# A six-stage Perceiver-and-experts kernel: VectorE work of the recurrence moved, capped expert layer's rows added in memory, last layer's rows stored weighted

## The diff under test

In the state-space stage the product `delta * xc` goes from VectorE to GpSimd, ScalarE copies it to PSUM, and the term `Dp * xc` becomes a matmul with a diagonal matrix. In both expert layers the router works in two halves of 8 tiles, keeps its logits in PSUM, runs most of the shared expert's products (all of them in the last layer), and stores the scores beside the normed rows, so that a gathered row (320 numbers instead of 256) carries its weights; the block's outcome is weighted as it leaves PSUM. Buffers for 16 blocks replace those for 8, so the loops have half as many rounds. In the capped layer the weighted rows are added in memory, in turn to one of three tables, and the combine part reads three tables in place of six rows a token. In the last layer the stores by slot and the 128 gathers stay; VectorE only adds.

```diff
@@ state-space stage
-        xcp = sb("xcp", [P, NCH, NB, LP])
+        xcp = sb("xcp", [P, 2, NB, LP])
+        dx = sb("dx", [P, GT])
+        ddiag = sb("ddiag", [P, NCH, P])
...
+                    if nq == 0:
+                        pe.wait_ge(sem("ddiag"), NCH)
+                        pe.matmul(psy[:, k % 2, :], ddiag[:, c, :], xc[:, g % 2, c, :], start=True, stop=False)
...
+                    elif name == "I":
+                        a.wait_ge(sem("dx"), k + 1)
+                        if k >= 2:
+                            a.wait_ge(sem("scan"), NQ * (k - 1))
+                        a.activation(pdx[:, k % 2, :], dx[:, :], ACT.Copy).then_inc(sem("pdx"), 1)
...
+                    q.tensor_tensor(dx[:, :], delta[:, c, :], xc[:, g % 2, c, :], ALU.mult).then_inc(sem("dx"), 1)
...
-                    v.tensor_tensor(pdx[:, k % 2, :], delta[:, c, :], pdx[:, k % 2, :], ALU.mult).then_inc(sem("dx"), 1)
...
-                    v.scalar_tensor_tensor(psy[:, k % 2, :], xc[:, g % 2, c, :], Dp[:, c:c + 1], psy[:, k % 2, :], ALU.mult, ALU.add
-                                           ).then_inc(sem("y"), 1)
@@ expert layers
-    R = 8
+    R, XR = 16, 4
+    FIRST, SECOND = (3, 8) if capped else (2, 4)
...
-                    with sp.Fori(0, NT // 2) as p:
-                        for u in range(2):
-                            sp.wait_ge(rs("xs_ready", u), p + 1)
-                            sp.dma_start(xn.rearrange("(t p) d -> t p d", p=P)[2 * p + u], ln.xs[:, u, :]).then_inc(rs("xs_stored", u), 16)
+                    for t in range(NT):
+                        sp.wait_ge(rs("xr"), t + 1)
+                        sp.dma_start(xn[P * t:P * t + P, 0:D], xr[:, t % XR, :]).then_inc(rs("xr_stored", t % XR), 16)
+                    if capped:
+                        for j in range(R):
+                            expert_weights(sp, j, j)
...
+                    sp.dma_start(xn[:, D:D + E].rearrange("(t p) e -> p t e", p=P), sc[:, :, :]).then_inc(rs("scores_stored"), 16)
...
+                    for m in range(FIRST, SECOND):
+                        units(m)
...
-            xb = x.sb("xb", [P, R, D])
+            xb = x.sb("xb", [P, R, D + E])
...
-                        g.indirect_dma_start(out=y, out_offset=bass.IndirectOffsetOnAxis(ap=dest[:, b:b + 1], axis=0), in_=yb[:, j, :],
-                                             in_offset=None, bounds_check=T * K - 1, oob_is_err=False).then_inc(xs("y_stored", j), 16)
+                        if n:
+                            g.wait_ge(xs("y_added", s), 16 * n)
+                        g.indirect_dma_start(out=totals[s], out_offset=bass.IndirectOffsetOnAxis(ap=dest[:, b:b + 1], axis=0), in_=yb[:, b % R, :],
+                                             in_offset=None, compute_op=ALU.add).then_inc(xs("y_added", s), 16)
...
+                        if not capped:
+                            b = v.value_load(ebrow[0:1, bass.ds(b, 1)], min_val=0, max_val=E - 1)
+                            v.wait_ge(xs("y_stored", j), 16 * p)
                         v.wait_ge(xs("y_done", u), used(p, j) + 1)
-                        v.tensor_copy(yb[:, j, :], psyy[u][:, 0:D]).then_inc(xs("yb", u), 1)
+                        v.tensor_scalar(yb[:, j, :], psyy[u][:, 0:D], xb[:, j, bass.ds(b + D, 1)], None, ALU.mult).then_inc(xs("yb", u), 1)
@@ combine
-            RB = 3
-            yg = c.sb("yg", [P, RB, K, D])
+            RB = 4
+            yg = c.sb("yg", [P, NG, NSUM, 4, D]) if capped else c.sb("yg", [P, RB, K, D])
...
-                            ins = v.scalar_tensor_tensor(xt, yg[:, u, k, :], wts[:, t, k:k + 1], xt, ALU.mult, ALU.add)
+                                ins = v.tensor_tensor(X[:, t, :], X[:, t, :], yg[:, u, k, :], ALU.add)
...
+                        for s in range(NSUM):
+                            v.tensor_tensor(xg, xg, yg[:, g, s, :, :], ALU.add).then_inc(cs("summed"), 1)
```

More of the change, by code:

```diff
@@ L44 @@
 HB0 = 64
-SLOTS0 = E * CAP0
 NB1 = T * K1 // P + E
-SLOTS1 = NB1 * P
+NSUM = 3
 HK = 16
@@ L247, in stage_mla @@
         oT = sb("oT", [P, 2, 8, P])
-        NCL = 16
-        clear = sb("clear", [P, T * K0 * D // (P * NCL)])
-        y_clear = d["y0"].rearrange("(n p r) d -> n p (r d)", n=NCL, p=P)
+        NCL = 2
+        clear = sb("clear", [P, (T + P) * D // (P * NCL)])
+        y_clear = [d[f"y{layer}{n}"].rearrange("t d -> (t d)").rearrange("(m p f) -> m p f", m=NCL, p=P)[m]
+                   for layer in range(1) for n in range(NSUM) for m in range(NCL)]
         psk = ps("psk", [P, 4, 512])
@@ L417, in _ @@
             def _(sp):
-                for n in range(NCL):
-                    if n < NT - 3:
-                        sp.wait_ge(sem("x_added"), n + 1)
+                for n in range(len(y_clear)):
+                    sp.wait_ge(sem("x_added"), n + 1)
                     sp.dma_start(y_clear[n], clear[:, :]).then_inc(sem("y_clear"), 16)
-                sp.wait_ge(sem("y_clear"), 16 * NCL)
+                sp.wait_ge(sem("y_clear"), 16 * len(y_clear))
             @block.gpsimd
@@ L982, in _ @@
                         v.tensor_scalar(cdiag[:, c, k, :], ident[:, :], convw[:, c, k:k + 1], None, ALU.mult).then_inc(sem("cdiag"), 1)
+                for c in range(NCH):
+                    v.tensor_scalar(ddiag[:, c, :], ident[:, :], Dp[:, c:c + 1], None, ALU.mult).then_inc(sem("ddiag"), 1)
                 v.wait_ge(sem("A_exp"), 1)
@@ L1056, in stage_moe @@
     NSB = len(SBW)
-    xn, y = d[f"xn{layer}"], d[f"y{layer}"]
-    R = 8
+    xn = d[f"xn{layer}"]
+    totals = [d[f"y{layer}{n}"] for n in range(NSUM)] if capped else None
+    y = None if capped else d["y1"]
+    R, XR = 16, 4
+    UNITS = NSB * NG
+    FIRST, SECOND = (3, 8) if capped else (2, 4)
     with st.ctx:
+        tok, dest = sb("tok", [P, NB_], U32), sb("dest", [P, NB_], U32)
+        ebrow = sb("ebrow", [1, NB_], U32)
+        gslot = None if capped else sb("gslot", [P, NT, K], U32)
+        ws13, ws2 = sb("ws13", [P, KD, 2, SI]), sb("ws2", [P, NSB, D])
@@ L1070, in stage_moe, with expert_weights @@
-        oh = sb("oh", [P, NT, K, E], BF16)
-        slotf = sb("slotf", [P, NT, K])
+        w13 = sb("w13", [P, R, KD, sum(CW)]) if capped else None
+        w2 = sb("w2", [P, R, NHB, D]) if capped else None
+        x = Stage(nc, f"m{layer}x")
+        xs = x.sem
         r = Stage(nc, f"m{layer}r")
         rs = r.sem
+        def expert_weights(sp, b, j):
+            sp.dma_start(w13[:, j].rearrange("p k i -> p (k i)"), d[f"m{layer}_w13"][bass.ds(b, 1)].rearrange("o p n -> (o p) n")).then_inc(xs("w", j), 16)
+            if capped:
+                sp.dma_start(w2[:, j, 0, :], d[f"m{layer}_w2"][bass.ds(b, 1), 0:P].rearrange("o p d -> (o p) d")).then_inc(xs("w", j), 16)
+                sp.dma_start(w2[HB0:HB0 + I0B, j, 1, :], d[f"m{layer}_w2"][bass.ds(b, 1), P:I0].rearrange("o p d -> (o p) d")).then_inc(xs("w", j), 16)
@@ new lines, in shared_products, with shared_silu @@
+        def shared_products(pe, m, gate, up):
+            g, n = m // NSB, m % NSB
+            for k2, out in enumerate((gate, up)):
+                for k in range(KD):
+                    mm = pe.matmul(out[0:SBW[n]], ws13[:, k, k2, P * n:P * n + SBW[n]], xnT[:, k, GT * g:GT * g + GT],
+                                   start=(k == 0), stop=(k == KD - 1))
+            mm.then_inc(rs("gu"), 1)
+        def shared_silu(a, m, gate):
+            a.wait_ge(rs("gu"), m + 1)
+            if m >= 2:
+                a.wait_ge(rs("hs"), m - 1)
+            w = SBW[m % NSB]
+            a.activation(sgs[0:w, m % 2, :], gate[0:w], ACT.Silu).then_inc(rs("sgs"), 1)
@@ L1096, in stage_moe @@
             top, topi, topf = r.sb("top", [P, NT, 8]), r.sb("topi", [P, NT, 8], U32), r.sb("topf", [P, NT, 8])
-            pr = r.sb("pr", [P, NT, K, E])
+            pr = r.sb("pr", [P, HN, K, E])
             ltrib, onesb = r.sb("ltrib", [P, P], BF16), r.sb("onesb", [P, P], BF16)
             before = r.sb("before", [P, NT + 1, E])
-            sloti = r.sb("sloti", [P, 2, NT, K], I32)
+            if not capped:
+                sloti = r.sb("sloti", [P, 2, NT, K], I32)
+                nb = r.sb("nb", [P, 4, E])
+                nbi = r.sb("nbi", [P, 2, E], I32)
+                ebc = r.sb("ebc", [P, 2])
+                gt8, gs = r.sb("gt8", [P, NT, NGR, 8]), r.sb("gs", [P, NT, NGR])
+                gm = r.sb("gm", [P, NT, NGR])
             place = r.sb("place", [P, 2, NT, K])
+            slotv = r.sb("slotv", [P, 2, NB_])
             HQ = 16
@@ L1104, in stage_moe @@
             atb = r.sb("atb", [P, HQ, NA], F16)
[L1105 to L1109, removed]
+            psT = [r.ps(f"psT{n}", [P, 512]) for n in range(2)]
             psl = r.ps("psl", [P, NT, E])
@@ L1113, in stage_moe, with gate_up @@
             table = psc[:, 0:8, :].rearrange("p t e -> p (t e)")[:, 0:NA]
+            def gate_up(m):
+                if m != FIRST:
+                    q = (psl, pst)[m % 2]
```

(171 more changed lines are left out.)

355 lines of the change are left out of this document (147 added, 208 removed).

## The program it belongs to

```python
# state-space layer, per channel d and state n
h[l] = exp(delta * A) * h[l-1] + delta * B * xc
y = einsum('bldn,bln->bld', hs, C) + Dp * xc
out = (y * silu(z)) @ W_out.T

# capped layer: 64 experts, 6 per token, at most 128 tokens each
weights = softmax(x @ gate_w.T)[top 6]
y[tok] += w * w2[e] @ (silu(w1[e] @ x) * (w3[e] @ x))   # slots >= 128 dropped
y += shared expert of width 352

# last layer: 64 experts, 8 per token, no cap, group-limited routing
weights = 2.5 * s / (sum of the 8 chosen s + 1e-20), s = sigmoid(x @ w_router)
y[tok] += w * expert(x); y += shared expert of width 128
```

## Where the time went without the edit

| | before |
|---|---|
| median of 3 runs | 2609.09 us |
| profiled execution: time, span | 2602.93 us, 2601.3 us |
| granted TensorE clock, mean | 0.869 |
| busy: TensorE matmul, VectorE, GpSimd, ScalarE | 1960.5, 1615.3, 1186.4, 1051.0 us |
| capped layer: router, blocks, combine | about 899 to 1008, 1008 to 1237, 1237 to 1334 us |
| last layer: blocks, combine | about 2017 to 2411, 2411 to 2601 us |
| moved by DMA | 274.39 MB |

### Its profile

One profiled execution on the slowest core, in us unless ns is written; L12 is line 12 of the kernel. 1 busy time (PEld: TensorE's weight loads), 2 busy tenths in 40 slices (PEclk: granted clock), 3 DMA queues, 4 the chain that ended last, 5 costly groups with the idle time before them and its releaser, 6 DMA issues. The chain is left out here.

```text
span 2601.3 us, 40021 instructions
## 1 busy us (share of the span) xinstructions
PE 1960.5 (75%) x11306; PEld 1333.7 (51%) x11307; DVE 1615.3 (62%) x3487; ACT 1051.0 (40%) x3039; POOL 1186.4 (46%) x983
## 2 busy tenths in 40 slices
PE   5799958887886547888867999788635799998310
PEld 5378823242422234666436888576522688786100
DVE  6599729999999765223765777455579233332633
ACT  1477546757474135333025777423215222222000
POOL 1487506666666402555003555355300554442774
PEclk9699979999999956899968999899855899999655
DMA  7212221303030004665331111000040788899332
GB/s 216 71 66 77 89 86 75 130 1 131 0 131 0 27 30 139 190 210 157 120 92 37 34 30 34 27 1 1 25 150 1 245 279 275 270 260 215 100 116 82
DMA packets 163388, 274.39 MB, mean 105 GB/s; under 512 B 28674, under 2 KB 95340, under 8 KB 163061
## 3 DMA queue, kind: packets, MB, share of 16 engines
q1 hardware_dynamic: 108788, 186.31, 22.5%
q0 software_dynamic: 24320, 58.81, 8.6%
q10 hardware_dynamic: 30144, 27.62, 3.1%
HBM read 223.03 MB, written 56.90 MB: 108 GB/s over the span
## 5 line engine op out<-in xcount | busy, mean ns | idle before, releaser
L965 POOL TENSOR_TENSOR b_h<-b_h,b_bcb 128x1024 f32<-128x1024 f32 x128 | 302.0, 2359 | 182.7 <-DVE b_h L1007 181.8
L833 PE MATMUL b_psy<-b_h,ident 128*128 128x512 f32 x512 | 262.3, 639 | 101.8 <-POOL b_h L965 101.6
L1398 POOL DMA_INDIRECT m1x_xb<-scratch_xn,m_tok x192 | 181.9, 948 | 341.4 <-issue 281.5
L1007 DVE TENSOR_TENSOR_SCAN b_h<-b_dA,b_pbx 128x1024 f32<-128x1024 f32 x128 | 292.6, 2286 | 4.4
L833 PEld LDWEIGHTS b_psy<-b_h,ident 128*128 128x128 f32 x512 | 92.9, 196 | 256.1 <-POOL b_h L965 151.3
L1496 DVE TENSOR_TENSOR m1x_hT<-m1x_sg,m1x_psh 128x128 f32<-128x128 f32 x192 | 55.3, 288 | 267.6 <-issue 142.3
L1436 PE MATMUL m1x_psh<-m1x_xe,m1x_w 128*128 128x128 f32 x1536 | 210.4, 281 | 10.2 <-DMA m1x_w<-in_m_w 9.8
L934 ACT ACTIVATE b_dA<-b_delta,b_A 128x504 f32<-128x504 f32 x256 | 167.5, 706 | 109.2 <-DVE b_h L1007 100.9
L1436 PEld LDWEIGHTS m1x_psh<-m1x_xe,m1x_w 128*128 128x128 f32 x1536 | 191.0, 195 | 15.3 <-issue 8.6
L1760 POOL TENSOR_TENSOR x_s<-x_s,x_rs 128x1024 f32<-128x1024 f32 x64 | 121.3, 1895 | 133.2 <-DVE x_rs L1927 133.1
L1461 ACT ACTIVATE m1x_xe<-m1x_psx 128x256 f32<-128x256 f32 x192 | 73.8, 384 | 266.4 <-DVE m1x_yb L1506 250.1
(11 more groups left out here) (419 smaller groups left out, 4667.1 us busy)
## 6 DMA issues: line engine op xcount, KB each, us to landing
m1x_w<-in_m_w SPq DMA_DIRECT2D x192, 256.0 KB
b_bcb<-scratch_bc_rows SPq DMA_DIRECT2D x64, 512.0 KB, 4.7
scratch_y<-m1x_yb ACTq DMA_DIRECT2D x192, 128.0 KB
m0x_w<-in_m_w SPq DMA_DIRECT2D x64, 368.0 KB
scratch_y<-a_clear SPq DMA_DIRECT2D x16, 768.0 KB
m0c_yg<-scratch_y SPq DMA_DIRECT2D x16, 768.0 KB, 4.5
a_c<-in_ctxT SPq DMA_DIRECT2D x16, 512.0 KB, 3.6
m0x_w<-in_m_w SPq DMA_DIRECT2D x64, 128.0 KB
```

Of the source, the lines that this page charges most:

```text
L833: mm = pe.matmul(psy[:, k % 2, :], ident[:, :], h[:, u % HB, j, :], start=(nq == 0 and j == 0), stop=(nq == NQ - 1 and j == CQ - 1))
L965: q.tensor_tensor(hs, hs, bcb[:, 1, CQ * nq:CQ * nq + CQ], ALU.mult).then_inc(sem("hc"), 1)
L1007: v.tensor_tensor_scan(h[:, u % HB].rearrange("p j n -> p (j n)"), dA[:, u % DB].rearrange("p j n -> p (j n)"), pbx[:, :, :].rearrange("p ...
L1398: g.indirect_dma_start(out=xb[:, j, :], out_offset=None, in_=xn, in_offset=bass.IndirectOffsetOnAxis(ap=tok[:, b:b + 1], axis=0)).then_inc ...
```

## Timing with the edit

New time over old: 1.0178, so slower.

The change made the kernel slower: 2655.54 us, the median of 8 runs (2649.66 to 2657.93), against 2608.55 us for the kernel before (8 runs), a ratio of 1.0178 with a 95% interval of 1.0164 to 1.0192. The profiled execution has a span of 2651.1 us, 49.8 us more than the 2601.3 us of before.

What follows compares the result with a forecast made beforehand. Stages do not overlap, so each was costed by its slowest engine. Gains of 20 + 18 + 12 + 5 + 50 + 5 + 5 = 115 us, some perhaps lost to larger transfers, gave 2500 us, range 2455 to 2560.

Steps and rivals of the forecast that it cites:

- the register load: Last layer's blocks: with rows a quarter wider, it eats most of what fewer loop rounds give; 5 us gained.
- the costing of these blocks by their slowest engine: Last layer's blocks: stages do not overlap, so the slowest engine sets the cost; TensorE 96% busy, DMA at 0.89.
- The state-space layer: VectorE, busy 487 of 560 us, loses operations of 11.7 and 10.8 us; 20 us gained, allowing for longer chain starts.
- the sum: Gains over all stretches: 20 + 18 + 12 + 5 + 50 + 5 + 5 = 115 us.
- The capped layer's router: First router: loses VectorE's 13.8 us store wait and part of the table's building; shared products fill TensorE's idle time; 18 us.
- the last layer's was to gain 12: Second router, in the last layer: 12 us gained.
- The capped layer's blocks and combine part: Blocks near TensorE's rate, 5 us from fewer rounds and early weights; combine about 50 us shorter, 48 tile additions replacing weighted adds.
- The feared way to a slower kernel: Capped layer's blocks: adding scatters wait for those three earlier; 18 us apiece makes about 2660 us; slower given 0.09.
- The last combine part: Last layer's combine: set by GpSimd's 128 gathers, 994 ns each plus 38.4 us of gaps, which stay; 5 us gained.

## Looking back

### Why the prediction was wrong

The forecast was 2500 us, faster by about 109 us; the kernel came out at 2655.54 us, slower by 47 us. The main cause is one term: the register load that the change puts on VectorE before it scales each of the last layer's 192 block outcomes. The prediction held that the wider rows and this load would "eat most of" what fewer loop rounds give, with 5 us gained. Measured, those blocks went from 395.0 to 535.4 us. With the load taken out, and a fixed column in place of the loaded one, the changed kernel took 2526.51 us; with the load kept and only its value left unused it took 2634.61 us; with the load and the scaling alone put into the kernel before, that one took 2741.05 us instead of 2605.95.

The step that failed is the costing of these blocks by their slowest engine. TensorE was 96% busy there and VectorE a third busy, so the load got no price of its own, as if a short addition to VectorE fell into VectorE's idle time. That idle time was no slack. ScalarE issued the store of a block's outcome before the gate of the next block, the gate was needed for VectorE's product, and the product stood before VectorE's next outcome: a ring with no free step, 1.85 us a turn before and 2.67 us after (medians). With ScalarE's store moved one step later, and the load left in, the kernel took 2495.91 us and the blocks 378.6 us, less than in the kernel before (395.0 us): the load costs the time because it stands on this ring. What it still costs with the ring open no run shows. The trace of before held the evidence: of ScalarE's 266 us of idle time before it took the next rows, 250 us were put down to VectorE's outcome.

The Trainium skill, "Perfetto Trace Analysis", section "Identifying the Most-Contended Engine", says that for VectorE and ScalarE the occupancy is a fair measure of how near they are to their roofline, and to optimize the engine with the highest. These runs do not contradict that, but show what the measure leaves out: before, VectorE was busy for 122 of 395 us and ScalarE for 109, and yet what was added to VectorE lengthened the stretch almost one for one. The Trainium skill, "Perfetto Trace Analysis", section "Optimization Strategy", says to look for the gaps of the engine in question and for what releases it; the gaps here (in the kernel after, 395 of ScalarE's 412 us of idle time before the next rows ended with VectorE's outcome) agree with that.

Point by point, for the rest:

- The state-space layer was to gain 20 us by taking two operations of 22.5 us off VectorE. It gained 12.6 us: VectorE's busy time fell by 20.3 us and its waits rose by 7.7 us. VectorE's first product there starts 2 us later after the stage's beginning, its input now passing GpSimd and ScalarE, and its waits before the gating product rose from 13.2 to 18.0 us. The first attention layer ended 5 us earlier, and the sum had nothing for it; it clears smaller tables, but whether that is the reason no run tested.
- The capped layer's router was to gain 18 us and gained 5.7; the last layer's was to gain 12 and lost 5.9. In the capped layer's, VectorE's wait for the stores did go from 13.8 to 4.0 us and its busy time from 77.3 to 73.5 us, but its other waits grew by 7.9 us, among them 7.2 us for the shared expert's gates. In the last layer's, VectorE got more operations, 583 instructions and 130 us busy against 540 and 120 us. This rests on the two traces alone; no run takes the router's changes apart.
- The capped layer's blocks and combine part were to gain 55 us together and gained 66.4. For the combine part the mechanism was right: VectorE's 96 weighted additions of 485 ns became 12 additions of 1225 ns (forecast were 48 of at most half a microsecond), and it took about 41 us instead of 100. The blocks, costed as near TensorE's rate, took about 220 us instead of 228, but at GpSimd's pace: its gather and adding scatter came every 3.19 us, 204 us in 64 blocks, against 188 us of busy TensorE.
- The feared way to a slower kernel, that each adding scatter must land before the one three blocks later, did not come about: GpSimd waited 2.7 us in all for the 64 of them to land. The way that the kernel did become slower, the load on VectorE, was not among the feared ones.
- The last combine part was to gain 5 us, set by GpSimd's 128 gathers; it gained 6.0.

Without the misjudged term the sum was near: it held 110 us for all other stretches, and they gave 90.6. Part of that is luck, since the routers gave 30 us less than forecast, while the capped layer's blocks and combine part gave 11 us more and the attention layers 6 us that the sum did not have. So it is partly luck, too, that the kernel with the store moved came out at 2495.91 us, close to the forecast of 2500.

### What to carry to other kernels

Before pricing an addition by the idle time of its engine, follow that idle time to what ended it, and that engine's wait to what ended it in turn; if the walk comes back to the start within one block, what is added on it can count in full, however idle the engines look, as it did here (135 us lost in 192 blocks of the kernel before, for about 137 us added). In a loop that is pipelined by hand, try the store of an engine that also feeds the next block a step later, so that waiting for the outcome does not hold up the next block's input; here that gave 156.8 us back. A value read into a register at run time was a cost in the instruction stream (about 0.65 us of idle time a block here) that a list of busy times does not show; look for it in the idle time marked "issue" and in the view of its source line.

### What the runs showed of the hardware

- Loading one number into a register on VectorE took 309 ns for the load itself (median of 192), and with its register operations and check it left 0.6 to 0.7 us of idle time between VectorE's operations on either side. It did not run ahead of the waiting operation in front of it: in one block of the changed kernel VectorE's product starts at 2203.41 us, after 1.26 us of idle time, and the load's first instruction at 2203.42; in the other blocks, too, the load began only after the product in front of it had started, 0.11 us behind it in the median. The Trainium skill, "Perfetto Trace Analysis", section "Sequencer Loop", lists that the sequencer pushes an engine instruction into a queue, and that the instruction then waits for its semaphores. Read that way, the load might have run in the idle time; this trace shows that here it did not. The product waits for two semaphores, and the instruction on VectorE's queue for one of them was over by 2201.72 us, so that one is not the reason; what the reason is remains open.
- The indirect stores that add in memory took GpSimd 1583 ns each, against 1021 ns for the plain scatters of before (medians of 64); the plain ones also carry a bounds check, and no run separates the two. With a gather of about 1.0 us for each block, GpSimd's instructions followed one another in 3.19 us a block with gaps of 0.30 us, from the loop's first block to its last, so that GpSimd now sets the pace of the capped layer's blocks.
